# A graph network's source passes: the steps of the running sums placed singly between VectorE's large operations

### What does this kernel compute?

```python
h = relu(layernorm(x)); x = x + two_hops(h, edge_weight, edges)       # layer 0: sum of weight * x[src], twice
h = relu(layernorm(x)); x = x + gcn(h, edges, W, b)                   # layer 1: degree-normalised sum, then bias
h = relu(layernorm(x)); x = x + gin(h, edges, W1, b1, W2, b2)         # layer 2: (h + sum of h[src]) through two products
h = relu(layernorm(x)); x = x + messages(h, src, dst, edge_attr, ...) # layer 3: edge network, sum, update network
```

### What does the change do?

The runs are taken apart. `source_sums(own, k, n)` on VectorE issues up to n further steps of the phase's sums, whichever unit they belong to, as far as `h` is ready. It is called between VectorE's operations, mostly with n = 1: at 16 places from the start of a pass, then with 2 x 14 (for what is left of the pass before; this is normally nothing), and at seven places from the end of unit 0's normalisation, of which one asks for three steps and one for four. So 12 of unit 0's steps stand in its own pass, and its last two and unit 1's 14 in the next pass. In the last pass of a phase the runs stay as they were, behind the steps left over. On SyncE's queue the stores of a pass's sums move into the next pass accordingly.

```diff
# SyncE's queue, one_pass
+                if k is not None and not first:
+                    source_sums(k, i - 1, 0)
                 if k == 1 and first:
...
                         source_load(i + 1, b)
+                if k is not None and not first:
+                    source_sums(k, i - 1, 1)
                 if k is not None:
                     source_state(k, i, 0)
                 dense_store(l, 1)
-                if k is not None:
+                if k is not None and i == STEPS - 1:
                     source_sums(k, i, 0)
                 dense_next(j, 1)
                 if k is not None:
                     source_state(k, i, 1)
                 dense_store(l, 0)
-                if k is not None:
+                if k is not None and i == STEPS - 1:
                     source_sums(k, i, 1)
                 dense_next(j, 0)
# VectorE
-            def source_run(own, k, i, b, first):
...
+            def source_sums(own, k, columns):
...
+                for _ in range(columns):
+                    u, g = summed["unit"], summed["column"]
+                    if u == summed["ready"]:
+                        return
+                    i, b = u // 2, u % 2
+                    if g == 0:
+                        own.wait(f.state_ready.at(i, ("x", b)))
+                        if u:
+                            own.wait(f.acc_ready.at((u - 1) // 2, ("a", 1 - b)))
+                        if i:
+                            dve.wait_ge(f.stored[b], 16 * i)
+                    else:
+                        own.wait(summed["mark"])
+                    o, row, at = acc[b][:, g, :], h[b][:, g, :], ecol(i, b) + g
+                    if u == 0 and g == 0:
+                        ins = V.tensor_copy(o, row)
+                    else:
+                        prev = acc[b][:, g - 1, :] if g else acc[1 - b][:, G - 1, :]
+                        ins = V.scalar_tensor_tensor(o, prev, same[:, at:at + 1], row, ALU.mult, ALU.add)
+                    if g == G - 1:
+                        f.acc_ready.raise_by(ins, ("a", b))
+                        summed.update(unit=u + 1, column=0)
+                    else:
+                        summed.update(column=g + 1, mark=own.did(ins))
# VectorE, one_pass
+                source_sums(own, k, 1)
                 dense_spread(l, "l2", 0)
+                source_sums(own, k, 1)
                 dense_inverse(own, l, "l2", 0)
                 dense_normal(own, l, "l2", 0)
+                source_sums(own, k, 1)
                 if k == 1:
                     source_scale(own, i, 1)
+                    source_sums(own, k, 1)
                 dense_add(l, "x3", 1)
+                source_sums(own, k, 1)
                 if k == 1:
                     source_sum(own, i, 0)
+                    source_sums(own, k, 1)
                     source_scale(own, i, 0)
                 if k == 0:
                     source_mean(own, i, 0)
+                source_sums(own, k, 1)
                 dense_mean(own, j, 1)
+                source_sums(own, k, 1)
                 dense_spread(l, "l3", 1)
+                source_sums(own, k, 1)
                 dense_mean(own, j, 0)
+                source_sums(own, k, 1)
                 dense_inverse(own, l, "l3", 1)
                 dense_normal(own, l, "l3", 1)
+                source_sums(own, k, 1)
                 dense_centre(own, j, 1)
+                source_sums(own, k, 1)
                 dense_add(l, "x3", 0)
+                source_sums(own, k, 1)
                 if k == 0:
                     source_centre(own, i, 0, first)
+                    source_sums(own, k, 1)
                     source_mean(own, i, 1)
+                    source_sums(own, k, 1)
                 dense_centre(own, j, 0)
+                source_sums(own, k, 1)
                 dense_spread(l, "l3", 0)
+                source_sums(own, k, 1)
                 if between is not None:
                     sums_span(between)
                 dense_spread(j, "l1", 1)
+                source_sums(own, k, 1)
...
                 dense_normal(own, j, "l1", 1)
+                source_sums(own, k, 2 * G)
                 if k is not None:
                     source_spread(k, i, 1)
                     source_inverse(own, k, i, 0)
                     source_normal(own, k, i, 0, first)
                 dense_add(l, "out", 1)
+                source_sums(own, k, 1)
                 dense_normal(own, j, "l1", 0)
-                if k is not None:
-                    source_run(own, k, i, 0, first)
+                source_sums(own, k, G if last else 3)
                 dense_add(j, "x2", 1)
+                source_sums(own, k, 1)
                 if k is not None:
                     source_inverse(own, k, i, 1)
                     source_normal(own, k, i, 1, first)
+                source_sums(own, k, 1)
                 dense_spread(j, "l2", 1)
+                source_sums(own, k, 1)
                 dense_add(l, "out", 0)
+                source_sums(own, k, 1)
                 dense_inverse(own, j, "l2", 1)
                 dense_normal(own, j, "l2", 1)
-                if k is not None:
-                    source_run(own, k, i, 1, first)
+                source_sums(own, k, 2 * G if last else 4)
                 dense_add(j, "x2", 0)
```

More of the change, by code:

```diff
@@ L2259, in source_normal @@
                                        ("x", b))
-            def source_run(own, k, i, b, first):
-                f = sp_[k]
[L2263 to L2272, removed]
+                if summed["phase"] != k:
+                    summed.update(phase=k, unit=0, column=0, ready=0, mark=None)
@@ new lines, in source_normal @@
+                summed["ready"] += 1
+            summed = {"phase": None, "unit": 0, "column": 0, "ready": 0, "mark": None}
+            def source_sums(own, k, columns):
+                if k is None:
+                    return
+                f = sp_[k]
+                if summed["phase"] != k:
+                    summed.update(phase=k, unit=0, column=0, ready=0, mark=None)
+                for _ in range(columns):
+                    u, g = summed["unit"], summed["column"]
+                    if u == summed["ready"]:
+                        return
+                    i, b = u // 2, u % 2
[18 more added lines that the diff above has]
+                        summed.update(column=g + 1, mark=own.did(ins))
@@ L2285, in one_pass @@
             def one_pass(k, i, first, j, l, between=None):
[L2286 to L2289, removed]
+                own = owns[k] if k is not None else apart
+                last = k is not None and i == STEPS - 1
                 if k == 1 and first:
```

### What does the profiler show before the change?

The page is one execution under the profiler, slowest core; times in us unless marked ns, Lnnn a source line. Parts: engine busy times, 40 slices in busy tenths (PEclk is TensorE's granted clock), DMA queues, the critical chain, the costliest instruction groups (busy, mean ns, idle before and its releaser), DMA issues. The chain is left out here.

```text
span 4648.1 us, 60613 instructions
## 1 busy us (share of the span) xinstructions
PE 3551.7 (76%) x18706; PEld 2849.4 (61%) x18706; DVE 3028.8 (65%) x7287; ACT 2009.5 (43%) x5132; POOL 3371.6 (73%) x2845
## 2 busy tenths in 40 slices
PE   5666766666749999995777777888846988888894
PEld 3444434344439989994555555666735777777773
DVE  5544443434435665665999985999966887777771
ACT  3344443434411111113656655666623655556462
POOL 5788888888868888887667643676756677777764
PEclk8676666767655555557999998999977999999996
DMA  7433332323335444443344331544543332323220
GB/s 282 123 46 58 46 59 45 58 46 49 43 54 89 88 80 88 88 57 76 111 129 132 108 134 61 186 158 162 176 151 93 118 110 89 121 78 124 76 78 21
DMA packets 335552, 452.17 MB, mean 97 GB/s; under 512 B 208143, under 2 KB 233333, under 8 KB 334804
## 3 DMA queue, kind: packets, MB, share of 16 engines
q1 hardware_dynamic: 159268, 361.69, 22.2%
q0 software_dynamic: 176064, 87.78, 15.5%
HBM read 258.41 MB, written 225.60 MB: 104 GB/s over the span
## 5 line engine op out<-in xcount | busy, mean ns | idle before, releaser
L928 POOL DMA_INDIRECT ga<-table,isl x784 | 818.1, 1043 | 248.0 <-issue 230.2
L999 POOL DMA_INDIRECT xu<-acc,osl x392 | 621.0, 1584 | 154.6 <-issue 108.3
L1207 PE MATMUL tp<-xw,cc 128*128 128x394 f32 x784 | 408.1, 618 | 352.9 <-DVE cc L2013 259.5
L1062 POOL DMA_INDIRECT out_x<-acc,osl x392 | 431.6, 1101 | 180.5 <-issue 118.5
L1207 PEld LDWEIGHTS tp<-xw,cc 128*128 128x128 f32 x784 | 139.7, 217 | 608.8 <-ACT found L1529 322.6
L928 POOL DMA_INDIRECT ga<-xu,isl x392 | 418.1, 1067 | 121.5 <-issue 113.5
L1244 PE MATMUL tp<-us,wide 128*128 128x64 f32 x1568 | 416.9, 422 | 96.1 <-DVE wide L2127 96.0
L1244 PEld LDWEIGHTS tp<-us,wide 128*128 128x128 f32 x1568 | 380.0, 332 | 101.1 <-issue 62.1
L1257 PE MATMUL tp<-acc,wide 128*128 128x64 f32 x1560 | 423.2, 427 | 0.8
L1560 ACT ACTIVATE acc<-tp,h 128x64 f32<-128x64 f32 x392 | 102.0, 311 | 700.5 <-PE tp L1257 574.3
L959 POOL DMA_INDIRECT hop_even<-acc,osl x196 | 321.7, 1641 | 92.5 <-issue 56.4
(11 more groups left out here) (378 smaller groups left out, 9250.1 us busy)
## 6 DMA issues: line engine op xcount, KB each, us to landing
wide<-xu SPq DMA_DIRECT2D x84, 448.0 KB, 4.9
zx<-key_rows SPq DMA_DIRECT2D x28, 896.0 KB, 4.6
out_x<-wide SPq DMA_DIRECT2D x56, 448.0 KB, 4.7
table<-acc SPq DMA_DIRECT2D x56, 448.0 KB, 2.8
xf<-xs SPq DMA_DIRECT2D x56, 448.0 KB, 3.5
wide<-table SPq DMA_DIRECT2D x56, 448.0 KB, 6.7
xu<-in_x SPq DMA_DIRECT2D x25, 1000.0 KB, 5.8
hop_even<-zeros SPq DMA_DIRECT2D x1, 12544.0 KB, 39.3
```

Source lines behind the costliest of these rows:

```text
L928: nc.gpsimd.indirect_dma_start(o[:, g, :], None, table, bass.IndirectOffsetOnAxis(idx[:, g:g + 1], 0)).then_inc(s, 16)
L999: nc.gpsimd.indirect_dma_start(xu, bass.IndirectOffsetOnAxis(osl[b][:, g:g + 1], 0), acc[b][:, g, :], None, bounds_check=all_max, oob_is_e ...
L1062: nc.gpsimd.indirect_dma_start(out, bass.IndirectOffsetOnAxis(osl[b][:, g:g + 1], 0), acc[b][:, g, :], None, bounds_check=nodes_max, oob_i ...
L1207: f.key_row.raise_by(nc.tensor.matmul(tp[1][:, at:at + KEYS], reach[:, g * P:g * P + P], key_steps, start=True, stop=True), ("g", b, g))
```

### How fast was the old version?

| what | value |
|---|---|
| median of 3 runs | 4646.6 us (4644.78 to 4653.85) |
| profiled execution, its time | 4650.24 us |
| profiled execution, its span | 4648.1 us |
| VectorE (DVE) busy over the span | 3028.8 us (65%) |
| TensorE (PE) busy | 3551.7 us (76%) |
| GpSimd (POOL) busy | 3371.6 us (73%) |
| ScalarE (ACT) busy | 2009.5 us (43%) |
| steps of the source sums (`acc<-acc,same,h`) | 782, the first at 2187.3 us, the last at 3481.1 us |
| busy in 2187 to 2760 us (k = 0, 573 us) | DVE 520.40, PE 437.86, POOL 383.28, ACT 340.31 |
| busy in 2850 to 3481 us (k = 1, 631 us) | DVE 540.78, PE 492.49, POOL 404.41, ACT 353.49 |

### What happened to the run time?

The edit cost 1.2% of the run time.

The changed kernel takes 4704.6 us (median of 6 runs, 4699.79 to 4705.75) against 4647.6 us: a ratio of 1.012, 95% interval 1.0107 to 1.0133. It is 57 us slower. The profiled execution spans 4703.3 us.

What follows compares the result with a forecast made beforehand. VectorE bounds the first two thirds of a source pass, TensorE's products the last third. Net +0.7 us in 13 passes and +1.9 us in 11 later ones, 9 + 21 = 30 us: 4676 us, range 4610 to 4706.

Steps and rivals of the forecast that it cites:

- the term for the end of the pass: Last third of a source pass: shortened runs of steps return about 1.3 us (earlier phase), 0.1 (later), plus 0.4 in both.
- Cost of a single step: VectorE's sum steps: 0.20 us each between two large operations, against 0.32 us each in a run.
- Cost of the early steps: First two thirds of a pass: 16 moved steps add 3.2 us, less 0.8 vanishing in short waits, so 2.4 us.
- the shortened first run: First of the two runs in the last third of a pass: by estimate 0.4 us comes back in both phases.
- its 1.3 us: Second run in the last third, earlier phase: it ends at 2468.90 us, TensorE's product at 2467.64; shortening returns about 1.3 us.
- The strongest way to the other side: Last third follows VectorE after all: some 26 passes each save 2.5 us, about 4582 us; no separate chance given.
- The moved stores: Stores of the sums move into the next pass, some 20 us ahead of their buffer's next use; no cost counted.

### Why was the prediction right in direction and where a term was wrong?

The forecast was slower, 4676 us, from +2.4 us per pass for 16 steps moved into the first two thirds and about 0.5 us (later phase) to 1.7 us (earlier phase) given back at the end. The kernel took 4704.6 us, 57 us more than before instead of 29. A pass grew by 2.2 us in the earlier phase (k = 0) and by 2.6 us in the later (k = 1), where 0.7 and 1.9 us were forecast. The direction came out for the reason given. That the time still lies inside the stated range, 1.4 us below its end of 4706, is luck: the term for the end of the pass had the wrong sign.

**The main cause.** VectorE's list is the path in the first two thirds of a source pass, and TensorE's chain is in the last third. The change moves 16 of 28 steps from where VectorE would have waited for TensorE anyway to where most of them delay the pass: there they add 2.0 to 2.7 us to it. With 14 of those 16 steps left out of the changed kernel it took 4647.5 us, a ratio of 1.0002 (0.9993 to 1.0012) to the kernel before: the whole loss of 57 us is gone. With 13 of 14 steps of every run left out of the kernel before it took 4609.4 us, only 36 us less, though some 215 us of VectorE's list were gone (26 passes of 8.3 us); so the runs had been almost free in their old place. The steps left at the end have a share of their own, which depends on the first: with all 16 early steps in place, 12 late steps put in one run where VectorE waits brought 27 us back.

**Cost of a single step: right.** A step between two large operations was put at 0.20 us, and the steps in the first two thirds start 0.19 to 0.20 us ahead of the next operation. In a run a step takes 0.32 us. VectorE's busy time did fall, by 43 us, but that is worth nothing where VectorE then waits: its waits for TensorE in front of the additions x2 rose from 22.7 to 170.3 us.

**Cost of the early steps: about right.** It was put at 2.4 us per pass: 3.2 us of steps less 0.8 us that vanish in short waits. In the later phase it was 2.0 us. Most of it, 1.5 us, lies between the two additions x3, where VectorE waits for nothing, and the waits for ScalarE that were to take 0.8 us did so: 8.1 us in ten passes before, none after. In the earlier phase they took less (12.2 us in twelve passes fell to 9.8), and the steps cost about 2.7 us: 1.4 us between the two x3 and 1.3 us from there to out of lane 1. That the first three intervals together grew by only 1.8 us there is due to TensorE's clock. In the kernel before, the first interval (x2 lane 0 to x3 lane 1) takes 6.7 to 7.0 us in seven of twelve passes, with a granted clock of 0.75 to 0.78, and 5.4 us in the other five, with 1.00. In the changed kernel it takes 5.4 us in all twelve, with 1.00, and so it does with 14 of the 16 steps left out. Why the low clock no longer falls there stays open.

**What comes back at the end of the pass: the step that failed.** It was forecast as a gain of about 1.7 us per pass in the earlier phase and 0.5 us in the later, because the shortened runs let the next additions start when TensorE delivers. The end of the pass became longer instead, by 0.4 and 0.7 us. Two things were missed.

- From the first x2 to the addition out of lane 0, VectorE is on the path again (x2 waits for TensorE, and out follows in VectorE's list). Three single steps stand in this piece: 3.51 us became 4.07 in the earlier phase and 3.27 became 3.87 in the later. The forecast had let 0.4 us come back from the shortened first run, where 0.1 and 0.2 us did (out of lane 1 to the first x2), and priced these three steps at nothing. With the 12 late steps put in one run into the wait before the first x2, the kernel took 4677.1 us, 27 us less, and this piece was 3.31 us in the later phase.
- From out of lane 0 to the second x2, the forecast read its 1.3 us from one pass of the earlier phase in which TensorE ran at full clock. Six of twelve passes of the kernel before are of that kind (6.7 us); in the other six (7.1 to 7.2 us) VectorE already waited 0.33 to 0.44 us for TensorE behind the run, so that there was nothing to give back. One of these waits is shown below. On average that interval went from 6.96 to 6.91 us, since in eight of twelve passes of the changed kernel it takes 7.3 to 7.5 us and only in four 5.8 us. In one of the slow passes the granted clock of this interval is 0.77 and TensorE's six products take 1.51 us, in a quick one it is 1.00 and they take 0.83 us. TensorE waits for VectorE about 2 us and then 0.4 to 0.5 us ahead of its products in both kinds of pass, so the gap alone does not tell them apart, and what picks the slow passes stays open.

```profile
2336.54 0.17 DVE L2193 SCALAR_TENSOR_TENSOR mean_row<-st,mm 128x14 f32<-128x14 f32 x1 [0.43 <-PE mm L1135]
```

The granted clock of TensorE, changed kernel: one quick interval whole, then a slow one and its slow part (start:end in us, length, busy us and instructions of PE, PEld, DVE, ACT, POOL, then PEclk, the granted share of full clock).

```profile
2480.11:2485.85 5.74, 4.04 (x33) 3.82 (x34) 3.62 (x10) 2.04 (x3) 4.52 (x5) 1.00 0.70 252
```

```profile
2385.30:2392.73 7.43, 5.73 (x33) 5.38 (x34) 3.70 (x10) 2.00 (x3) 5.63 (x6) 0.77 0.59 209
2387.90:2391.60 3.70, 3.64 (x17) 3.54 (x18) 1.05 (x4) 1.42 (x2) 2.79 (x4) 0.54 0.46 158
```

A share of 0.54 is close to the lower of the clock's two levels, 1.2 of 2.4 GHz. The Trainium skill, page "TensorE: Matmul & The Clock Gate", section "Part 1: The HAM clock gate", says that the throttled clock is the default and that activity releases it. The trace agrees in that the low clock begins behind waits of TensorE and ends in the middle of its work: in a slow pass of the later phase seven transposes take 0.95 us at 3188.37 us and 1.54 us at 3189.75 us, behind a wait of 0.43 us, and six products take 1.51 us at 3191.46 us and 0.83 us at 3193.45 us, with no wait between.

**The strongest way to the other side** was said to be that the end of the pass follows VectorE, so that each pass saves 2.5 us and the kernel takes about 4582 us. It did not happen: TensorE's chain starts with the addition out, and the runs that were shortened stand behind that.

**The moved stores** were held harmless. With the stores moved and the early steps left out the kernel is level with the one before, and in the changed kernel's trace no step of the sums waits for a store. That speaks for it; the stores were not moved alone.

The Trainium skill, page "Perfetto Trace Analysis", section "Optimization Strategies", advises that when TensorE idles for another engine, the engine that blocks the critical path is what to improve. The trace agrees for the first two thirds of the pass, where 14 steps less on VectorE's list brought 57 us, and shows the limit: 215 us taken off VectorE where it then waits for TensorE brought 36 us.

### What carries over to other kernels?

Short work of an engine that sits in front of its wait for another engine is nearly free, even in its slow form; moved to a place where that engine's list is the path, it costs most of its start-to-start time, even in its quick form (here 2.0 to 2.7 us of 3.2 us per pass). So before spreading a dependent run, look at the operation behind it: if it starts when another engine's result lands, the run is hiding that latency, and making it shorter only makes the wait longer. Choose places by which wait ends last there, and not by VectorE's busy time, which fell here by 43 us while the time rose by 57. And read a slack from several passes: the one pass that the forecast read was one of two kinds.

### What did the hardware show beyond that?

A dependent step of 64 columns, held by a semaphore on the one before, starts 0.32 us after it, and the next independent operation 0.19 to 0.20 us after a step, though a step lasts 0.28 us: consecutive independent operations overlap by about 0.08 us. The Trainium skill, page "VectorE: DVE Perf Modes", section "The DRAIN you can't avoid", says that the next operation does not start before the pipe of the last is empty, that one which is not held starts earlier, and that in its copies "the semaphore costs nothing extra here". The trace agrees with the second: an independent operation starts 0.08 us before the end of a step of 0.28 us. A step that waits for the step before starts 0.12 us later than an independent operation does; whether that is the semaphore or the dependence was not taken apart.
